# Last router of a fused transformer kernel: wide logits of all chunks in one PSUM bank, token logits by direct matmuls, and Silu on ScalarE

**Profiler page.** The page is one execution under the profiler, slowest core; times in us unless marked ns, Lnnn a source line. Parts: engine busy times, 40 slices in busy tenths (PEclk is TensorE's granted clock), DMA queues, the critical chain, the costliest instruction groups (busy, mean ns, idle before and its releaser), DMA issues. The chain is left out here.

```text
span 1919.6 us, 39505 instructions
## 1 busy us (share of the span) xinstructions
PE 1652.8 (86%) x13628; PEld 1252.4 (65%) x13628; DVE 1405.2 (73%) x3853; ACT 1193.7 (62%) x2786; POOL 692.3 (36%) x666
## 2 busy tenths in 40 slices
PE   8999999999999999838776879999899989823871
PEld 6666666666666666537664458887788867612761
DVE  6888888888888888676566667876787757668324
ACT  7888888888888888545455656663566534511323
POOL 0122222222222222206455038883688820000772
PEclk9999999999999999868897789999999999955886
DMA  7000000000000000135651000000000000050544
GB/s 246 2 2 2 2 2 2 2 2 2 2 2 2 2 2 2 50 54 111 110 128 51 1 1 1 1 1 1 1 1 2 1 5 1 4 163 0 128 85 100
DMA packets 63895, 61.14 MB, mean 32 GB/s; under 512 B 10682, under 2 KB 53668, under 8 KB 63572
## 3 DMA queue, kind: packets, MB, share of 16 engines
q1 hardware_dynamic: 51236, 40.98, 7.1%
q0 software_dynamic: 10384, 16.59, 5.3%
q10 hardware_dynamic: 2080, 1.05, 0.2%
HBM read 39.60 MB, written 18.73 MB: 30 GB/s over the span
## 5 line engine op out<-in xcount | busy, mean ns | idle before, releaser
L377 ACT ACTIVATE prob<-prob,negmax 128x512 f32<-128x512 f32 x512 | 368.2, 721 | 52.0 <-DVE negmax L453 51.9
L167 POOL TENSOR_TENSOR x<-x,scaled 128x512 f32<-128x512 f32 x128 | 164.1, 1282 | 638.9 <-DVE scaled L474 629.8
L453 DVE CUSTOM_DVE_ANT_0 prob<-score_ps,bias 128x512 f32<-128x512 f32 x512 | 336.5, 685 | 5.0 <-issue 0.7
L276 PE MATMUL work_ps<-probT,val 128*64 128x512 f32 x1024 | 234.3, 600 | 0.0
L239 PE MATMUL score_ps<-k,q 64*128 64x512 f32 x1536 | 229.3, 415 | 3.4 <-DVE negmax L453 3.2
L461 DVE COPY probT<-turn_ps 128x512 f32<-128x512 f32 x256 | 176.0, 688 | 69.4 <-PE turn_ps L260 65.0
L260 PEld LDWEIGHTS turn_ps<-ident,prob 64*128 64x128 f32 x4096 | 163.2, 139 | 87.0 <-ACT prob L377 52.7
L362 ACT COPY probT<-turn_ps 128x512 f32<-128x512 f32 x256 | 148.7, 581 | 76.1 <-PE turn_ps L260 76.1
L260 PE MATMUL turn_ps<-ident,prob 64*128 64x64 f32 x4096 | 177.7, 226 | 3.1 <-DVE probT L461 1.8
L239 PEld LDWEIGHTS score_ps<-k,q 64*128 64x128 f32 x1536 | 134.8, 188 | 28.0 <-DVE k L437 2.5
L276 PEld LDWEIGHTS work_ps<-probT,val 128*64 128x64 f32 x1024 | 68.0, 137 | 114.2 <-issue 109.0
(11 more groups left out here) (513 smaller groups left out, 4123.1 us busy)
## 6 DMA issues: line engine op xcount, KB each, us to landing
ew<-L_ffn_fc_weight SPq DMA_DIRECT2D x32, 256.0 KB, 3.2
bias<-bias_line SPq DMA_DIRECT2D x16, 448.0 KB, 7.9
mid_rows<-row SPq DMA_DIRECT2D x40, 128.5 KB, 4.0
last_rows<-row SPq DMA_DIRECT2D x40, 64.0 KB
rows_dram<-qk SPq DMA_DIRECT2D x1, 2304.0 KB, 18.6
x_rows<-x SPq DMA_DIRECT2D x4, 512.0 KB, 7.3
acc_dram<-zero POOLq DMA_DIRECT2D x1, 2048.0 KB, 16.4
out<-x SPq DMA_DIRECT2D x4, 512.0 KB
```

The lines of the kernel that those rows point to most:

```text
L167: pool.tensor_tensor(mine, mine, scaled[a][:, :, :], ALU.add).then_inc(added, 1)
L276: mm = pe.matmul(work[0][head(a), :], val[p // 2 % 2][:, c, p % 2 * 2 + a, :], probT[:, c, a, :], start=(c == 0), stop=(c == QT - 1))
L377: act.activation(mine, mine, ACT.Exp, bias=negmax[p % 2][:, i, a:a + 1], scale=-1.0, accum_out=total[p % 4][:, i, a:a + 1]).then_inc(exp_d ...
L453: dve.tensor_tensor_reduce(prob[p % 2][a][:, i, :], score_ps[i % 2][a][:, :], bias[:, h, first:first + SEQ][:, ::-1], -1.0, 3.0e38, ALU.ad ...
```

**Timings so far.**

| what | us |
|---|---|
| median of 3 runs | 1923.25 |
| lowest, highest | 1920.6, 1926.09 |
| profiled execution, its own time | 1921.56 |
| span of the profile | 1919.6 |
| PE busy (matmul) | 1652.8 (86%) |
| DVE busy | 1405.2 (73%) |
| ACT busy | 1193.7 (62%) |
| POOL busy | 692.3 (36%) |

**Task.**

```python
# end of L1_attn: theta was trained by two steps before
h_q = jax.nn.swish(q_ttt @ theta['gate']) * (q_ttt @ theta['val'])    # 4096 tokens, 128 -> 512
o = h_q @ theta['proj'] @ proj_w + proj_b                             # 512 -> 128
x = _layernorm(x + o)
# start of L1_ffn: 16 experts, each takes its 256 best tokens
rms = jnp.sqrt(jnp.mean(xf * xf, axis=-1, keepdims=True) + EPS)
xn = xf / rms * norm_weight
logits = xn @ router_weight.T + router_bias
probs = jax.nn.softmax(logits, axis=-1)
_, idx = jax.lax.top_k(logits.T, top_k)
```

**Change tried.** ScalarE computes Silu of `ou_ps` straight into `s`, and VectorE's first multiply goes. The router's weights lie in columns 112 to 127 of a zeroed tile `spaced` of 240 columns. A window of 128 columns of it, shifted by 16 for each chunk, makes a matmul that puts the chunk's logits in its own 16 of the 128 partitions and adds zero to the rest, so that all 8 chunks add up in one PSUM bank `wide_ps`. One ScalarE instruction copies that bank with the bias to `by_expert`, at the end; the copies per chunk and the DMAs are gone. The logits by token are no longer turned back: `logit_ps` is opened with a matmul of a line of ones by the bias line (`open_logits`), and each tile of `xT` then is the stationary operand of a matmul by the router's weights (`logits`). The bias column is loaded by 8 small DMAs and the bias line by another, and GpSimd clears three tiles.

```diff
--- before.py
+++ after.py
@@ -1872,25 +1872,25 @@
         wpp = core.sb(st, "wpp", [P, HC, D])
         wg, wv = ([core.sb(st, f"o{n}_{half}", [P, HID], F32R) for half in ("hi", "lo")] for n in ("wg", "wv"))
         trained = [(keep["gate"], wg), (keep["val"], wv)]
-        sg, s = ([core.sb(st, f"{n}{i}", [P, SEQ]) for i in range(2)] for n in ("osg", "os"))
+        s = [core.sb(st, f"os{i}", [P, SEQ]) for i in range(2)]
         hT = [core.sb(st, f"ohT{i}", [P, HC, SEQ]) for i in range(2)]
         norms = Norms(core, st, 2, [8, 16, 24, 28, 32])
         exp_warm = core.sb(st, "exp_warm", [P, 1])
         nw, ratio = core.sb(st, "nw", [P, D]), core.sb(st, "ratio", [P, TILES])
-        rw, rwT = core.sb(st, "rw", [E_1, D]), core.sb(st, "rwT", [P, E_1])
-        rb_col = core.sb(st, "rb_col", [E_1, 1])
-        wide = core.sb(st, "wide", [E_1, CHUNKS, SEQ])
+        rw, spaced = core.sb(st, "rw", [E_1, D]), core.sb(st, "spaced", [P, 2 * P - E_1])
+        rwT = spaced[:, P - E_1:P]
+        first_line, rb_line, rb_col = core.sb(st, "first_line", [P, P]), core.sb(st, "rb_line", [P, TILES, E_1]), core.sb(st, "rb_col", [P, 1])
         m, r = core.sb(st, "m", [P, TILES]), core.sb(st, "r", [P, TILES])
         w = core.sb(st, "w", [P, TILES, E_1])
         u_ps, v_ps = ([core.ps(st, f"{n}{i}", [P, SEQ]) for i in range(2)] for n in ("ou_ps", "ov_ps"))
         o_ps, turn_ps = core.ps(st, "oo_ps", [P, 4, D]), core.ps(st, "turn_ps", [P, 4, P])
-        logit_ps, wide_ps = core.ps(st, "logit_ps", [P, TILES, E_1]), core.ps(st, "wide_ps", [E_1, SEQ])
-        names = ("p_in", "fused", "fuse_copied", "biased", "w_hi", "w_lo", "u_done", "sg_ready", "s_ready", "h_ready", "o_done", "added",
+        logit_ps, wide_ps = core.ps(st, "logit_ps", [P, TILES, E_1]), core.ps(st, "wide_ps", [P, SEQ])
+        names = ("p_in", "fused", "fuse_copied", "biased", "w_hi", "w_lo", "u_done", "s_ready", "h_ready", "o_done", "added",
                  "r_in", "w_in", "rw_turned", "rw_copied", "by_act", "ratio_ready", "row_ready", "turn_done", "xT_ready", "logits_done",
-                 "wide_done", "wide_ready", "spread_out", "did", "exp_done", "q_turned", "q_hi", "q_lo", "by_dve")
-        (p_in, fused, fuse_copied, biased, w_hi, w_lo, u_done, sg_ready, s_ready, h_ready, o_done, added,
+                 "wide_done", "cleared", "line_in", "col_in", "spread", "did", "exp_done", "q_turned", "q_hi", "q_lo", "by_dve")
+        (p_in, fused, fuse_copied, biased, w_hi, w_lo, u_done, s_ready, h_ready, o_done, added,
          r_in, w_in, rw_turned, rw_copied, by_act, ratio_ready, row_ready, turn_done, xT_ready, logits_done,
-         wide_done, wide_ready, spread_out, did, exp_done, q_turned, q_hi, q_lo, by_dve) = (core.sem(n) for n in names)
+         wide_done, cleared, line_in, col_in, spread_done, did, exp_done, q_turned, q_hi, q_lo, by_dve) = (core.sem(n) for n in names)
         block = st.enter_context(nc.Block())
         G, LAST = norms.G, CHUNKS - 1
         PAIRED = 3
@@ -1906,17 +1906,22 @@
         def _(sp):
             sp.dma_start(pw[:, :], ins["L1_attn_proj_w"]).then_inc(p_in, 16)
             sp.dma_start(pb[:, :], ins["L1_attn_proj_b"].partition_broadcast(P)).then_inc(p_in, 16)
+            rb = ins["L1_ffn_router_bias"]
             sp.dma_start(rw[:, :], ins["L1_ffn_router_weight"]).then_inc(w_in, 16)
-            sp.dma_start(rb_col[:, :], ins["L1_ffn_router_bias"].rearrange("(e a) -> e a", a=1)).then_inc(w_in, 16)
+            for c in range(CHUNKS):
+                sp.dma_start(rb_col[c * E_1:(c + 1) * E_1, :], rb.rearrange("(e a) -> e a", a=1)).then_inc(col_in, 16)
             sp.dma_start(nw[:, :], ins["L1_ffn_norm_weight"].partition_broadcast(P)).then_inc(r_in, 16)
-            for c in range(CHUNKS):
-                sp.wait_ge(wide_ready, c + 1)
-                sp.dma_start(by_expert[c * E_1:(c + 1) * E_1, :], wide[:, c, :]).then_inc(spread_out, 16)
-            sp.wait_ge(spread_out, 16 * CHUNKS)
+            sp.wait_ge(cleared, 3)
+            sp.dma_start(rb_line[0:1, :, :], bass.AP(rb.tensor, rb.offset, [[0, 1], [0, TILES], [1, E_1]])).then_inc(line_in, 16)
 
         @block.gpsimd
         def _(pool):
             norms.constants(pool)
+            pool.memset(spaced[:, :], 0.0).then_inc(cleared, 1)
+            pool.memset(flat(rb_line[:, :, :]), 0.0).then_inc(cleared, 1)
+            pool.memset(first_line[:, :], 0.0).then_inc(cleared, 1)
+            pool.wait_ge(cleared, 3)
+            pool.memset(first_line[0:1, :], 1.0).then_inc(cleared, 1)
             pool.wait_ge(p_in, 32)
             pool.tensor_tensor(x[:, :, :], x[:, :, :], pb[:, :].unsqueeze(1).to_broadcast([P, TILES, D]), ALU.add).then_inc(biased, 1)
 
@@ -1964,15 +1969,21 @@
 
             def widen(c):
                 pe.wait_ge(xT_ready, c + 1)
-                if c >= 1:
-                    pe.wait_ge(wide_ready, c)
-                pe.matmul(wide_ps[:, :], rwT[:, :], xT[:, c * SEQ:(c + 1) * SEQ], start=True, stop=True).then_inc(wide_done, 1)
-
-            def turn_back(c):
-                pe.wait_ge(wide_ready, c + 1)
-                for k in range(4):
-                    mm = pe.transpose(logit_ps[:, 4 * c + k, :], wide[:, c, k * P:(k + 1) * P], ident[0:E_1, 0:E_1])
-                if c == CHUNKS - 1:
+                mm = pe.matmul(wide_ps[:, :], spaced[:, P - E_1 - c * E_1:2 * P - E_1 - c * E_1], xT[:, c * SEQ:(c + 1) * SEQ],
+                               start=(c == 0), stop=(c == LAST), skip_group_check=True)
+                if c == LAST:
+                    mm.then_inc(wide_done, 1)
+
+            def open_logits():
+                pe.wait_ge(cleared, 4)
+                pe.wait_ge(line_in, 16)
+                pe.matmul(flat(logit_ps[:, :, :]), first_line[:, :], flat(rb_line[:, :, :]), start=True, stop=False, skip_group_check=True)
+
+            def logits(c):
+                pe.wait_ge(xT_ready, c + 1)
+                for t in range(4 * c, 4 * c + 4):
+                    mm = pe.matmul(logit_ps[:, t, :], xT[:, t * P:(t + 1) * P], rwT, start=False, stop=(c == LAST), skip_group_check=True)
+                if c == LAST:
                     mm.then_inc(logits_done, 1)
 
             def fuse():
@@ -1980,7 +1991,7 @@
                 for c in range(HC):
                     mm = pe.matmul(o_ps[:, c, :], wpT[:, c * P:(c + 1) * P], pw[:, :], start=True, stop=True)
                 mm.then_inc(fused, 1)
-                pe.wait_ge(w_in, 32)
+                pe.wait_ge(w_in, 16)
                 pe.transpose(logit_ps[:, 0, :], rw[:, :], ident[0:E_1, 0:E_1]).then_inc(rw_turned, 1)
 
             turn_q(0)
@@ -1994,6 +2005,7 @@
                 if n == 1:
                     pe.wait_ge(fuse_copied, 1)
                     pe.wait_ge(rw_copied, 1)
+                    open_logits()
                 if out_of(n):
                     output(n - 1, 0)
                 hidden(n, 2)
@@ -2003,33 +2015,31 @@
                 turn_q(2 * n + 2)
                 if chunk(n - 3):
                     turn(n - 3)
-                if chunk(n - 5):
-                    turn_back(n - 5)
                 if chunk(n - 4):
                     widen(n - 4)
+                    logits(n - 4)
             output(LAST, 0)
             output(LAST, 1)
             widen(LAST - 3)
             turn(LAST - 2)
-            turn_back(LAST - 4)
+            logits(LAST - 3)
             turn(LAST - 1)
             widen(LAST - 2)
-            turn_back(LAST - 3)
+            logits(LAST - 2)
             widen(LAST - 1)
-            turn_back(LAST - 2)
+            logits(LAST - 1)
             turn(LAST)
-            turn_back(LAST - 1)
             widen(LAST)
-            turn_back(LAST)
+            logits(LAST)
 
         @block.scalar
         def _(act):
-            def sigmoid(n, c):
+            def silu(n, c):
                 i = HC * n + c
                 act.wait_ge(u_done, i + 1)
                 if i >= 2:
-                    act.wait_ge(s_ready, i - 1)
-                act.activation(sg[c % 2][:, :], u_ps[c % 2][:, :], ACT.Sigmoid).then_inc(sg_ready, 1)
+                    act.wait_ge(h_ready, i - 1)
+                act.activation(s[c % 2][:, :], u_ps[c % 2][:, :], ACT.Silu).then_inc(s_ready, 1)
 
             def root(g):
 
@@ -2051,61 +2061,51 @@
                 act.wait_ge(turn_done, c + 1)
                 act.copy(xT[:, c * SEQ:(c + 1) * SEQ], flat(turn_ps[:, :, :])).then_inc(xT_ready, 1)
 
-            def copy_wide(c):
-                act.wait_ge(wide_done, c + 1)
-                act.activation(wide[:, c, :], wide_ps[:, :], ACT.Identity, bias=rb_col[:, 0:1]).then_inc(wide_ready, 1)
-
             copy_q(0)
             for whole, (hi, _) in trained:
                 act.copy(hi[:, :], whole[:, :]).then_inc(w_hi, 1)
             for n in range(CHUNKS):
-                sigmoid(n, 0)
+                silu(n, 0)
                 if settled(n):
                     root(group(n))
                 if chunk(n - 4):
```

(24 more changed lines are left out.)

**Forecast.** TensorE was taken to bound the stage until 1660 us, then ScalarE, its waits and a closing chain. Loop even, -1.4 us before the last hidden block, -0.3 at the end: about -1.7 us, giving 1921.5 us, range 1917.0 to 1925.5.

**Effect.** Run time stayed within half a per cent, down by 0.43%.

| | before | after |
|---|---|---|
| median, us (6 runs each) | 1921.92 | 1914.17 |
| lowest, highest | 1918.56, 1926.09 | 1911.53, 1915.56 |
| ratio after / before | | 0.9957, 95% interval 0.9942 to 0.9973 |
| profiled execution, us | 1921.56 | 1911.53 |

The changed kernel is faster by 0.43%, about 8 us, where 1.7 us were forecast with a range down to 1917.0 us. The forecast counted from 1923.25 us, the median of three runs of the kernel before; over six runs that median is 1921.92, so 1.3 us of the miss come from the base.

What follows compares the result with a forecast made beforehand.

Steps and rivals of the forecast that it cites:

- Until 1660 TensorE is the limit: Last TTT output stage: TensorE sets the pace until 1660 us, busy 18.95 of 20 us in the stretch shown.
- The 22 us of multiplies mostly off the path: Output stage: 32 VectorE multiplies, 22.0 us, are removed, but most of that saves no time because TensorE paces the loop.
- 2.5 us of gaps to close up to 1660: Loop up to 1660 us: TensorE's gaps were estimated to shrink by 2.5 us once the multiplies go.
- 1.4 behind: Around 1665 us: a copy to `wide` (about 0.7) and a multiply (0.69) leave the chain before the last hidden block, -1.4 us.
- TensorE's additions: Loop: opening bias matmul, 1.03 us, and direct logits, about 0.85 us per chunk against 0.42; +2.5 us with the opening.
- Silu at the sigmoid's price: ScalarE in the output stage: Silu should cost what Sigmoid does, 0.598 us in an earlier stage against 0.593.
- At the end 0.3 us from the last copy and turn-back: End of stage: waiting for the copy and the turn-back (1.2 us) give way to direct logits (0.85), -0.3 us.
- The strongest other way: Extra logits queue before the last turn, no gaps close, added router loads delay the first gate: 1927 us; slower given 0.04.

**Why the prediction was too small: the multiply was on the path more often than assumed, and the clock followed the waits.**

**Main cause.** The kernel is faster by 8 us (ratio 0.9957, 0.9942 to 0.9973), and in the profiles the changed stage is 6.0 us shorter. Most of that is Silu on ScalarE, which takes VectorE's first multiply out: with Silu alone the stage fell from 117.9 to 113.1 us and the kernel to 0.9974 of its time (1914.30 against 1920.51 us). With the new router alone the stage fell to 116.3 us and the kernel to 0.9982 (1915.90 us). Below, the stage is cut in three: a start up to TensorE's third hidden block, the loop from there to the last chunk's output (88.2 us before, 82.6 after), and a tail up to the first reduction of the logits (15.1 and 13.7). The forecast of -1.7 us counted from 1923.25 us, the median of three runs; over six runs it is 1921.92, so 1.3 us of the miss lie in the base.

**"Until 1660 TensorE is the limit": half right.** TensorE was busy for 81.25 of the loop's 88.18 us, but 6.93 us of idle time remained, and VectorE ended most of it. Each hidden block waits for the product `ohT` of the block two before it, and where TensorE had only short work between two blocks that product came late, by 0.3 to 0.8 us at a time. VectorE's total share of busy time hid this: it was idle for long stretches elsewhere in the same loop. One such place, before and after (start us, us, idle time in brackets):

```profile
1586.00 0.60 PE L1930 MATMUL turn_ps<-ident,qk 128*128 128x128 f32 x4
1587.08 0.47 PE L1941 MATMUL ou_ps<-turned_hi,owg_hi 128*128 128x512 f32 x1 [0.49 <-DVE ohT L2112]
```

```profile
1581.04 0.60 PE L1935 MATMUL turn_ps<-ident,qk 128*128 128x128 f32 x4
1581.40 0.47 PE L1946 MATMUL ou_ps<-turned_hi,owg_hi 128*128 128x512 f32 x1
```

**The 22 us of multiplies mostly off the path, with 2.5 us of gaps to close up to 1660 and 1.4 behind: the step that failed.** They were mostly off the path (22.0 us of multiplies gave 5.8 us of the loop with Silu alone), but the term was mis-sized. In the changed kernel TensorE's additions in the loop are the opening matmul at 0.87 us and, by starts in the timeline, four times widening and logits at 0.86 + 0.81 us, against four old widenings at 0.96 and three turn-backs at 0.35: 0.87 + 6.68 - 4.89 = +2.7 us. The loop fell by 5.6 us all the same, so 5.6 + 2.7 = 8.3 us were won, where 3.9 were put down (2.5 in the gaps, 1.4 ahead of the last hidden block). Silu alone won 5.8 us of the loop; the router alone made it 0.75 us shorter although it adds the 2.7. By place, steps of TensorE that had waited for `ohT` shrank by about 3.3 us in all. The two long waits for the rows gave 1.0 us each (before 1.97 us of idle, after 0.98). Each of them needed both parts of the change, as the rows wait for a chain through ScalarE and VectorE: without the multiply (0.69 us) the wait was 1.52, and without ScalarE's copy (0.66 us) it was 1.39. Behind the first of these waits 1.5 us more were won by the clock (next paragraph). Ahead of the last output it was 0.9 us: the widening there was no longer slow, and the last `ohT`, for which TensorE had stood 0.37 us after it, was no longer waited for. The first such wait, before and after:

```profile
1642.48 1.11 PE L1962 MATMUL turn_ps<-ident,qk 128*128 128x128 f32 x4 [1.97 <-DVE qk L2149]
...
1644.06 1.89 PE L1969 MATMUL wide_ps<-xT,rwT 128*16 128x512 f32 x2
```

```profile
1634.89 0.66 PE L1967 MATMUL turn_ps<-ident,qk 128*128 128x128 f32 x4 [0.98 <-DVE qk L2149]
1635.38 1.02 PE L1972 MATMUL wide_ps<-xT,spaced 128*128 128x512 f32 x2
```

**The clock: left out of the sum.** Behind the first 1.97 us of idle time the granted clock went to half of full speed, 1.2 instead of 2.4 GHz, for about 3.4 us; the turn took 1.11 us and the widening 1.89 where they take 0.66 and 1.03. When only the two long waits of the kernel before were filled with idle transposes, the clock stayed at 1.00 and the loop was 1.45 us shorter, in one run. The changed kernel gets that gain for nothing: behind its waits of 0.98 us the clock stayed at 1.00, in both of its profiles. So a forecast from durations of before has to ask at which clock they were taken.

**TensorE's additions: right.** Forecast +2.5 us with the opening, measured +2.7. Direct logits cost 0.81 us a chunk, 0.85 were forecast.

**Silu at the sigmoid's price: right.** 594 against 593 ns, and four table loads of 1283 ns each in front of it, as many as in front of the sigmoid. By the Trainium skill, page "ScalarE: Activation LUTs", section "What ACT_TABLE_LOAD costs", ACTIVATE runs at the same rate for every function and a table load takes about 1283 ns; the trace agrees with both.

**At the end 0.3 us from the last copy and turn-back: right for that piece, but the tail gave 1.4.** From the last widening to the reduction of the logits it was 2.26 us and is 1.96. The rest lies 8 us earlier. Before, the widening behind the last output could not start until ScalarE had copied the previous one out of the single bank. That copy stood behind four applies of the norm (`x<-x`, 1.65 us), which made 5.03 us of the last output and its wait, at full clock as well as at half:

```profile
1675.54 0.66 ACT L2056 ACTIVATE wide<-wide_ps,rb_col 16x512 f32<-16x512 f32 x1
...
1676.35 1.02 PE L1969 MATMUL wide_ps<-xT,rwT 128*16 128x512 f32 x2 [0.28 <-ACT wide L2056]
```

With all chunks adding up in one bank nothing has to be copied in between, and it is 3.65 us. With the router alone the tail was as short, 13.7 us; with Silu alone it was 15.0.

**The strongest other way (late loads hold up the first gate): the wait came, the loss did not.** VectorE stood 5.0 us for `nw` and its first product came about 1.4 us after Silu was done, yet TensorE ran without a gap up to its third hidden block. With the new router and VectorE's multiply kept, TensorE did wait there, 0.72 us for `ohT`. The changed kernel's start was 1.0 us longer than before (10.46 against 9.46 us) for another reason, the half clock: all of its first twelve hidden matmuls took 0.42 us or more from start to start, where eight did before. It needs no change of code: the same start took 9.46 us in the kernel before and 10.68 in the one with filled waits. Loop and tail together gained 7.0 us. The Trainium skill, page "TensorE: Matmul & The Clock Gate", section "Part 1: The HAM clock gate", calls the number of slow matmuls at a kernel's start "run-variable". The starts here, of a stage and not of a kernel, agree.

**What stays open.** The stage's 6.0 us less the 2.1 us given back behind it make 3.9 us, below the interval of the whole kernel (5.2 to 11.1 us by the ratio). The rest lies ahead of the stage, in code that is the same, and is not explained. There the two profiles differ by 5.96 us, and the same changed kernel moved by 3.2 us between two runs, so chance is a part. It may not be all: in six profiles the stage starts at 1573.7 and 1574.4 us where Silu and router are both the old ones, and at 1567.7 to 1571.2 in the four with Silu, the new router or both. At 861 us all six are within 0.9 us of each other; most of the difference has come by TensorE's first `u_ps` matmul of the second layer (1121.7 and 1122.9 us against 1115.0 to 1119.5). Whether the change moves the earlier code was not settled. Behind the stage 2.1 us were given back in both profiles of the changed kernel, 0.8 with Silu alone and 0.9 with the router alone; most of the 2.1 comes while the experts' results are scattered (93.7 us from the first scatter to the last before, 95.0 and 95.4 after). No run isolated why.

**What to carry to other kernels.**

Where two buffers are in flight, look for the longest work that stands between two blocks of the busiest engine and the shortest: an engine that is idle a quarter of the time can still be late at every short step, and here the loop won about twice what the shares of busy time had suggested (8.3 us against 3.9). Check the granted clock around each wait that a change shortens, since here a wait of 2 us cost 1.5 us more behind it; filling it with idle matmuls tells how much. A result that can add up in one bank until the end frees its reader and its writer from each other, and that was worth most in the tail here, where the reader had other work in front (5.03 us became 3.65).

**What the hardware did that was not expected.**

- An idle time of 1.97 us at the first long row wait was followed by half clock, one of 1.52 us (Silu alone) or of 1.39 us (router alone) in the same place was not, in one profile each. This is no threshold: behind the second wait the clock fell with Silu alone (idle 1.53 us) and did not with the router alone (1.39 us).
- The start of the stage took 9.46 and 10.68 us for the same code in two kernels, by when the clock came up; in two runs of the changed kernel it was 10.46 and 10.68.
- Eight loads of 64 bytes each took 3.67 us of SyncE's queue, 0.46 us apiece, as much as one load of 64 KB (0.42 us); what stands behind them in the queue comes later by that.
